# Recurrence of the first self attention: the drive added on VectorE in place of a product with the identity

**Profiler page.** One profiled execution on the slowest core, in us unless ns is written; L12 is line 12 of the kernel. 1 busy time (PEld: TensorE's weight loads), 2 busy tenths in 40 slices (PEclk: granted clock), 3 DMA queues, 4 the chain that ended last, 5 costly groups with the idle time before them and its releaser, 6 DMA issues. The chain is left out here.

```text
span 7062.9 us, 87813 instructions
## 1 busy us (share of the span) xinstructions
PE 5181.2 (73%) x28910; PEld 2821.8 (40%) x28965; DVE 4230.3 (60%) x14153; ACT 3156.3 (45%) x4529; POOL 2504.8 (35%) x1257
## 2 busy tenths in 40 slices
PE   4898899997485666567566655559955476888887
PEld 2444433332243444444444444436653343333324
DVE  3554444444454788888888888851244356666652
ACT  1522122222153677777777777732201231555551
POOL 1001244545102676677677666630011002000000
PEclk7999999998596666676667666669967787999998
DMA  5200000000421110011010000010011513222200
GB/s 107 38 1 0 32 10 10 1 1 2 75 38 48 31 35 21 10 30 23 22 26 20 26 10 10 10 37 1 0 43 37 88 24 72 56 56 35 41 10 25
DMA packets 160758, 205.06 MB, mean 29 GB/s; under 512 B 42599, under 2 KB 142126, under 8 KB 157486
## 3 DMA queue, kind: packets, MB, share of 16 engines
q1 hardware_dynamic: 133294, 157.97, 10.2%
q10 hardware_dynamic: 27008, 41.47, 3.9%
HBM read 143.04 MB, written 55.49 MB: 28 GB/s over the span
## 5 line engine op out<-in xcount | busy, mean ns | idle before, releaser
L1232 DVE MAX8 l_candidates<-psum 128x8 f32<-128x95 f32 (+1 forms) x4352 | 886.8, 248 | 336.9 <-PE psum L1073 336.4
L987 POOL TENSOR_TENSOR l_probs<-l_exps,l_kept_signs 128x1601 f32<-128x1601 f32 x256 | 800.7, 3128 | 498.2 <-ACT l_kept_signs L1183 497.8
L1086 PE MATMUL psum<-ident,l_probs 128*128 128x128 f32 (+1 forms) x3328 | 704.2, 373 | 307.6 <-ACT l_probsT L1163 288.1
L993 POOL TENSOR_TENSOR l_below<-l_exps,l_signs 128x1601 f32<-128x1601 f32 x256 | 801.2, 3130 | 241.7 <-ACT l_signs L1176 238.0
L1073 PE MATMUL psum<-l_ks,l_qs 96*128 96x512 bf16 (+1 forms) x1024 | 364.3, 505 | 537.8 <-ACT l_exps L1194 520.1
L1086 PEld LDWEIGHTS psum<-ident,l_probs 128*128 128x128 f32 (+1 forms) x3328 | 548.8, 194 | 445.8 <-ACT l_probsT L1163 376.2
L1163 ACT ACTIVATE l_probsT<-psum 128x1024 f32<-128x1024 f32 (+1 forms) x512 | 439.4, 858 | 611.8 <-PE psum L1086 611.8
L3811 ACT ACTIVATE l_ring<-psum 128x512 f32<-128x512 f32 (+1 forms) x832 | 468.2, 596 | 315.3 <-PE psum L3750 314.6
L3890 DVE TENSOR_REDUCE l_maxima<-psum 128x2 f32<-128x800 f32 (+1 forms) x512 | 481.5, 987 | 154.4 <-PE psum L3716 152.8
L1914 POOL TENSOR_TENSOR l_sums<-l_sums,l_ring 128x1024 f32<-128x1024 f32 x192 | 450.9, 2349 | 287.3 <-ACT l_ring L2032 285.8
L1263 DVE MAX8 l_next_best<-l_below 128x8 f32<-128x1601 f32 x256 | 465.9, 1820 | 40.3 <-POOL l_below L993 40.3
(11 more groups left out here) (586 smaller groups left out, 9567.3 us busy)
## 6 DMA issues: line engine op xcount, KB each, us to landing
l_ks<-l_k_parts SPq DMA_DIRECT2D x192, 100.1 KB, 3.2
l_ks<-l_k_parts SPq DMA_DIRECT2D x96, 200.1 KB, 7.1
l_k_parts<-l_parts SPq DMA_DIRECT2D x144, 128.0 KB
l_ks<-l_k_parts ACTq DMA_DIRECT2D x54, 256.0 KB, 8.5
l_q_parts<-l_parts SPq DMA_DIRECT2D x96, 128.0 KB
l_ctx_rows<-ctx_dram SPq DMA_DIRECT2D x8, 1536.0 KB
l_qs<-l_q_parts ACTq DMA_DIRECT2D x36, 256.0 KB, 16.4
l_v_kept<-l_v SPq DMA_DIRECT2D x4, 1872.0 KB, 6.7
```

The costliest lines, as they stand in the source:

```text
L987: pool.tensor_tensor(best.probs[:], best.exps[:, n % EXPS], bufs.kept_signs[:], ALU.mult).then_inc(probs_ready, 1)
L993: pool.tensor_tensor(best.below[:], best.exps[:, n % EXPS], bufs.signs[:], ALU.mult).then_inc(below_ready, 1)
L1086: last = t_.transpose(core.psum[0:r, 4 * BANK + j * P:4 * BANK + (j + 1) * P], best.probs[:, (kt + j) * P:(kt + j) * P + r], core.ident[:])
L1232: vec.max(bufs.candidates[:, n % 2, i * BEST:(i + 1) * BEST], core.psum[:, c:c + w]).then_inc(segment_step, 1)
```

**Starting point.**

| what | before |
|---|---|
| time, median of 3 | 7056.15 us |
| the profiled execution's own time | 7064.62 us |
| its span | 7062.9 us |
| mean granted TensorE clock | 0.799 |
| PE busy | 5181.2 us (73%) |
| DVE busy | 4230.3 us (60%) |
| ACT busy | 3156.3 us (45%) |
| stage of the recurrence, first product to last state | 430.85 to 599.47 us |

**Computes.**

```python
NUM_ITERS, DT = 8, 0.1
ctx = attn.reshape(b * s, d)
xs = _ln(x, g1, b1).reshape(b * s, d)
vs = jnp.zeros_like(xs)

def step(carry, _):
    xs, vs = carry
    u = jnp.tanh(ctx @ w_ctx + xs @ w_x + b_inl)
    vn = vs + DT * (u - xs - vs)
    xn_ = xs + DT * vn
    return ((xn_, vn), None)
(xs, vs), _ = jax.lax.scan(step, (xs, vs), None, length=NUM_ITERS)
```

**Modification.** TensorE no longer makes the product with the identity. VectorE adds the drive to the products, from PSUM and SBUF into `u` in SBUF, for turn i+1 ahead of its three operations of turn i. ScalarE takes the tanh of `u` in place.

```diff
 @block.tensor
             for i, (s, b) in enumerate(turns):
                 if s:
-                    pe.wait_ge(tanh_ready, i - B + 1)
-                for f in range(DT):
-                    nc.tensor.matmul(pair(b)[:, f], core.ident[:], drive[:, b, f], start=True, stop=False)
-                if s:
                     pe.wait_ge(state_ready, i - B + 1)
                 for f in range(DT):
                     for k in range(DT):
-                        last = nc.tensor.matmul(..., start=False, stop=(k == DT - 1))
+                        last = nc.tensor.matmul(..., start=(k == 0), stop=(k == DT - 1))
                 last.then_inc(products_ready, 1)
...
 @block.vector
+            def add_drive(i):
+                s, b = turns[i]
+                dve.wait_ge(products_ready, i + 1)
+                if s:
+                    dve.wait_ge(speed_ready, i - B + 1)
+                v.tensor_tensor(u[:, b], pair(b), drive[:, b], ALU.add).then_inc(driven, 1)
+
+            add_drive(0)
             for i, (s, b) in enumerate(turns):
+                if i + 1 < len(turns):
+                    add_drive(i + 1)
                 dve.wait_ge(tanh_ready, i + 1)
...
 @block.scalar
             for i, (s, b) in enumerate(turns):
-                act.wait_ge(products_ready, i + 1)
-                if s:
-                    act.wait_ge(speed_ready, i - B + 1)
-                nc.scalar.activation(u[:, b], pair(b), ACT.Tanh).then_inc(tanh_ready, 1)
+                act.wait_ge(driven, i + 1)
+                nc.scalar.activation(u[:, b], u[:, b], ACT.Tanh).then_inc(tanh_ready, 1)
```

More of the change, by code:

```diff
@@ L1559, in recurrence_stage @@
     turns = [(s, b) for s in range(steps) for b in range(B)]
-    with stage(nc, "products_ready", "tanh_ready", "speed_ready", "state_ready", "rest_ready") as (
-            block, products_ready, tanh_ready, speed_ready, state_ready, rest_ready):
+    with stage(nc, "products_ready", "driven", "tanh_ready", "speed_ready", "state_ready", "rest_ready") as (
+            block, products_ready, driven, tanh_ready, speed_ready, state_ready, rest_ready):
         pair = lambda b: core.psum[:, DT * b * BANK:DT * (b + 1) * BANK].rearrange("p (f n) -> p f n", n=BANK)
@@ L1575, in _ @@
                     for k in range(DT):
-                        last = nc.tensor.matmul(pair(b)[:, f], w_x[:, k, f * P:(f + 1) * P], state[:, b, k], start=False, stop=(k == DT - 1))
+                        last = nc.tensor.matmul(pair(b)[:, f], w_x[:, k, f * P:(f + 1) * P], state[:, b, k],
+                                                start=(k == 0), stop=(k == DT - 1))
                 last.then_inc(products_ready, 1)
```

**Outcome.** New time over old: 1.0189, so slower.

The changed kernel takes 7193.79 us (7193.04 to 7196.59, six runs), the kernel before, timed beside it, 7059.53 us (7056.01 to 7069.95). The ratio is 1.0189, 95% interval 1.0176 to 1.0202: 134 us slower, where 5 us less was forecast.

A forecast was written before the change was run, and what follows sets the result against it. TensorE was taken to bound the recurrence stage at 168.6 us, VectorE after the change at 162.1 us, 6.5 less; with up to 2 us for PSUM reads, 5 us of gain was taken: 7051 us, range 7044 to 7061.

The forecast's parts named there:

- TensorE bounds the stage at 5.15 us a turn: Recurrence before the change: 12 matmul records a turn at 0.43 us each set the pace, 168.6 us for the stage.
- VectorE takes over with four operations: Recurrence after the change: TensorE falls to 3.44 us a turn, VectorE limits at about 5.04 us.
- the tanh leaves the loop: Recurrence: VectorE's 1.4 us wait for the tanh goes, since its turn's add is issued one turn ahead.
- 123 operations run without a gap: VectorE from the second add: 31 adds, 32 speeds, 32 states and 28 rests take 155.0 us.
- The size of an operation, 1.26 us from start to start: VectorE in the recurrence: spacing of its three operations before the change, applied to all four after it.
- Reading PSUM would make the add 1.28 us long: VectorE's new add: 1.28 us against 1.23 for 1024 elements, 2 us over the stage.
- The stage was to give 5 to 6.5 us: Recurrence stage: 162.1 us, 6.5 less than before; 5 us of gain was taken after 2 us for PSUM reads.
- The reason given for a small chance of a gain over 14 us: Whole program: VectorE's operations leave no room for 14 us, so faster by over 0.2% got a chance of 0.05.
- the rival in which TensorE's idle time keeps the clock low through the stage: Recurrence: eight records take 6.9 us a turn, about 220 us in all, 7107 us; slower by over 0.2%: 0.10.

**Why the prediction was wrong.**

The main cause of the measured outcome: the change alters the order of a float32 sum in the recurrence and with it the last bits of the result, and 4,100 us later, in the cross attention of layer 1, a row keeps more than the 64 scores that it may keep. That starts an exact repair of its tile (128 rows of one head, one tile of 256) behind a branch. It costs 147.7 us (150.26 us from the copy of the flags that mark such tiles to the next product, 2.53 us in the kernel before). With the branch over the repair closed the changed kernel took 7058.03 us beside 7067.74 us of the kernel before, ratio 0.9989.

Point by point:

- TensorE bounds the stage at 5.15 us a turn: right. It was busy 153.15 of 154 us in the kernel before.
- VectorE takes over with four operations, the tanh leaves the loop and 123 operations run without a gap: right. In the changed kernel TensorE waits 1.08 us a turn for VectorE, and VectorE waits for products only ahead of the first two adds.
- The size of an operation, 1.26 us from start to start: too large for half of them. The three operations of the kernel before all but form a chain, each reading the one in front, and that spacing was carried over to an add that nothing next to it reads. Two of the four starts in a turn came 1.14 us behind the last. A turn took 4.78 us where 5.04 was forecast, the 123 operations 147.0 us where 155.0 was. With the add moved between speed and state, so that only one pair depends, a turn fell to 4.67 us.
- Reading PSUM would make the add 1.28 us long: it took 1.22, no longer than the others. The forecast went by an operation with a column as its scalar, which takes 484 ns for 256 columns from PSUM; a plain add of 256 columns from PSUM takes 390 to 426 ns in the kernel before. So the 2 us that the estimate added for PSUM were not there.
- The stage was to give 5 to 6.5 us; it gave 14.4 (168.62 to 154.18). With the repair closed the median of the whole program was 9.7 us under that of the kernel before. The reason given for a small chance of a gain over 14 us, that VectorE's operations leave no room for it, was wrong for the stage: it rested on the 1.26 us.
- The clock: the rival in which TensorE's idle time keeps the clock low through the stage, 7107 us, did not come. TensorE was busy for 3.7 us of each turn of 4.78 us, and the granted clock from 430 to 575 us was 1.00, its upper level, 2.4 GHz.
- The step that failed outright is the one that was not written down: that what happens outside the stage stays as it was, so that the sum over the stage is the sum over the program. The prediction priced instructions and took the result for the same. It is the same only within rounding, and the program branches on it: 147.7 us outside the stage, where the prediction had put nothing.

What the runs show of the link between rounding and repair. The same arithmetic at other times repaired the same tile. The drive summed last by TensorE, with no add of the drive on VectorE, repaired that tile too. Reversing the two halves of the contraction in the changed kernel moved the repair to another tile. Reversing eight products of the feed-forward layer behind an untouched recurrence brought a repair at a third (7219.53 us beside 7071.06), and reversing the contraction in the kernel before brought none. In all, two of three kernels with the drive first had no repair, and all of the seven kernels with the drive last that could repair, not all of them with different bits, had one. Three different tiles were repaired in all. So rounding alone, with the recurrence untouched, is enough to bring the repair; how much the change itself raises the odds is not settled. That such a row has its 64th and 65th score within a rounding of each other is argued from the count in the code and was not read out.

The Trainium skill, page "VectorE: DVE Perf Modes", section "The DRAIN you can't avoid", says that the next VectorE operation does not start until the pipe of the one in front is empty, but that one that is not held starts earlier; and that eight copies with a semaphore after each took as long as with one after the last. The trace agrees that operations can start earlier: those of 1.22 us that don't use each other's result start 1.13 to 1.15 us apart. An operation that waits for its neighbour's result starts 1.25 us behind it, so here the wait is not free.

**What to carry to other kernels.**

Before a change is priced, look for branches that depend on data anywhere behind it: a change that reorders a float32 sum can trip one thousands of microseconds later, and its price (here 148 us, of which 58 us do the work and 90 walk the loops) can be ten times the gain. When a result is far from the sum, line up the two traces instruction by instruction and find where the distance between them jumps, before explaining anything; with the fallback closed, the gain of the change itself can be timed. And space independent VectorE operations by rows of independent ones, not by rows of a chain.

**What the runs showed of the hardware that was not expected.**

- VectorE, 128 x 1024 float32: 1.25 us to the start of an operation that waits for the one in front, 1.13 to 1.15 us to one that does not, although each lasts 1.22. Placing an independent operation between a dependent pair gained 0.11 us a turn (4.78 to 4.67).
- An add with one operand in PSUM took 1215 to 1225 ns, as long as one with both in SBUF.
- Walking a loop of 64 heads with a flag to read in each cost 1.3 us a head on TensorE's queue with nothing in it, and 0.9 us on GpSimd's (58 reads behind the repaired tile, from 4746.0 to 4820.0 us on TensorE's queue, from 4745.7 to 4798.9 us on GpSimd's). A pass has two branches; one takes 208 ns on TensorE's queue and 45 ns on GpSimd's (medians of 122). The next product stands behind this walk on TensorE's queue: 92 us in all beside the repaired tile. The Trainium skill, page "Runtime: NRT & Kernel Launch", section "Instruction fetch mechanics", puts the read of a register at about 200 ns; the trace has 268 to 301 ns, by the engine, for the median read of a flag, so the read is about a quarter of a pass on TensorE's queue and a third on GpSimd's.
